# The last layer's loop over pairs of graphs, replaced by straight-line code for all eight graphs

## The diff under test

A new helper calls the same `step` functions in the same order for all 8 graphs, with the graph number always a constant of Python. The five calls of `walk` in the last layer become calls of it: SyncE, GpSimd, TensorE, ScalarE and VectorE. Layer 0 keeps `walk`.

```diff
+def walk_through(steps, lead, tail, step):
+    def at(k):
+        return (k // steps, k // steps % 2, k % steps) if 0 <= k < NB * steps else None
+
+    for n in range(-lead, NB * steps + tail):
+        b, st = (0, n) if n < 0 else (NB - 1, n - (NB - 1) * steps) if n >= NB * steps else divmod(n, steps)
+        step(lambda k, b=b: at(b * steps + k), st)
...
-            walk(sp, STEPS, 0, 15, step)
+            walk_through(STEPS, 0, 15, step)
...
-            walk(pool, STEPS, 0, 14, step)
+            walk_through(STEPS, 0, 14, step)
...
-            walk(pe, STEPS, 3, 9, step)
+            walk_through(STEPS, 3, 9, step)
...
-            walk(act, STEPS, 1, 8, step)
+            walk_through(STEPS, 1, 8, step)
...
-            walk(dve, STEPS, 2, 14, step)
+            walk_through(STEPS, 2, 14, step)
```

## The computation

```python
qkv = h @ W                       # h: (8, 1024, 128), W: (128, 384)
qkv = qkv.reshape(Bn, Nn, 3, H, HEAD_DIM).transpose(2, 0, 3, 1, 4)
q, k, v = (qkv[0], qkv[1], qkv[2])
mask = jnp.where(adj == 0, -jnp.inf, 0.0)
scores = jnp.einsum('bhid,bhjd->bhij', q, k) / np.sqrt(HEAD_DIM) + mask
attn = jax.nn.softmax(scores, axis=-1)
out = jnp.einsum('bhij,bhjd->bhid', attn, v)
out = out.transpose(0, 2, 1, 3).reshape(Bn, Nn, OUT_DIM)
x = _layernorm(x + out)
```

## The kernel as it stood

| | us |
|---|---|
| time, median of 3 (1536.36 to 1538.33) | 1536.39 |
| the profiled execution's own time | 1536.33 |
| its span | 1534.5 |
| TensorE matmul busy in the span | 1415.8 (92%) |
| VectorE busy | 1035.2 (67%) |
| ScalarE busy | 911.9 (59%) |
| GpSimd busy | 267.9 (17%) |

### Its profile

The page is one execution under the profiler, slowest core; times in us unless marked ns, Lnnn a source line. Parts: engine busy times, 40 slices in busy tenths (PEclk is TensorE's granted clock), DMA queues, the critical chain, the costliest instruction groups (busy, mean ns, idle before and its releaser), DMA issues. The chain is left out here.

```text
span 1534.5 us, 27803 instructions
## 1 busy us (share of the span) xinstructions
PE 1415.8 (92%) x9364; PEld 1100.4 (72%) x9364; DVE 1035.2 (67%) x2095; ACT 911.9 (59%) x1667; POOL 267.9 (17%) x406
## 2 busy tenths in 40 slices
PE   6999999979999999999589853899999999999997
PEld 4788888858888888888478432666666666666665
DVE  5988888943342242332378564789888898889897
ACT  3666666652141141232423556899998898889896
POOL 1244433310010010100180022011111111111112
PEclk9999999989999999999889975899999999999999
DMA  7000000000000000000000001352533334251510
GB/s 223 1 1 1 0 0 0 0 25 1 1 0 0 0 0 0 0 0 0 13 1 1 0 0 30 101 136 70 126 90 92 90 94 126 56 144 36 145 39 15
DMA packets 39939, 63.64 MB, mean 41 GB/s; under 512 B 4896, under 2 KB 22688, under 8 KB 39840
## 3 DMA queue, kind: packets, MB, share of 16 engines
q1 hardware_dynamic: 39456, 61.56, 15.4%
q10 hardware_dynamic: 384, 0.79, 0.2%
HBM read 39.26 MB, written 18.87 MB: 38 GB/s over the span
## 5 line engine op out<-in xcount | busy, mean ns | idle before, releaser
L1583 DVE CUSTOM_DVE_ANT_0 l_e_s<-l_pS,keep_neg_a 128x1024 f32<-128x1024 f32 x256 | 311.9, 1219 | 32.3 <-PE l_pS L1459 24.7
L1531 ACT ACTIVATE l_e_s<-l_e_s,l_rmin 128x1024 f32<-128x1024 f32 x256 | 296.3, 1157 | 15.0 <-DVE l_rmin L1583 14.5
L1442 PEld LDWEIGHTS l_pE<-keep_ident,l_e_s 128*128 128x128 f32 x2048 | 222.0, 141 | 97.3 <-issue 86.1
L1442 PE MATMUL l_pE<-keep_ident,l_e_s 128*128 128x128 f32 x2048 | 279.7, 280 | 8.5 <-issue 5.6
L679 PE MATMUL l_ps<-graph_a2t,l_n_hi 128*128 128x512 f32 x512 | 200.9, 392 | 4.4 <-DVE l_n_lo L802 4.4
L679 PE MATMUL l_ps<-graph_a2t,l_n_lo 128*128 128x512 f32 x512 | 200.3, 391 | 0.0
L1459 PE MATMUL l_pS<-l_k,l_q 128*128 128x512 f32 x512 | 192.7, 458 | 8.2 <-DMA l_q<-l_lo_s 8.2
L1539 ACT COPY l_et<-l_pE 128x512 f32<-128x512 f32 x256 | 148.9, 582 | 36.8 <-PE l_pE L1442 34.7
L1592 DVE COPY l_et<-l_pE 128x512 f32<-128x512 f32 x192 | 132.1, 688 | 16.7 <-PE l_pE L1442 15.7
L1473 PE MATMUL l_pV<-l_et,l_v_n 128*32 128x256 f32 x2048 | 136.4, 385 | 0.0
L140 POOL TENSOR_TENSOR l_ln_ve<-l_ln_mv,l_ln_consts 128x2 f32<-128x2 f32 x64 | 12.8, 200 | 673.4 <-DVE l_ln_mv L127 673.4
(11 more groups left out here) (219 smaller groups left out, 2524.9 us busy)
## 6 DMA issues: line engine op xcount, KB each, us to landing
l_k<-k_stage SPq DMA_DIRECT2D x28, 512.0 KB, 8.1
l_q<-q_stage SPq DMA_DIRECT2D x56, 256.0 KB, 5.0
keep_x_all<-in_x SPq DMA_DIRECT2D x8, 512.0 KB, 7.1
l_a_f<-in_adj SPq DMA_DIRECT2D x8, 512.0 KB, 9.4
out_x<-l_y SPq DMA_DIRECT2D x32, 128.0 KB, 1.8
k_stage<-l_hi_s SPq DMA_DIRECT2D x7, 512.0 KB, 2.6
k_stage<-l_lo_s SPq DMA_DIRECT2D x7, 512.0 KB, 3.6
q_stage<-l_hi_s SPq DMA_DIRECT2D x7, 512.0 KB, 2.6
```

The costliest lines, as they stand in the source:

```text
L1442: last = nc.tensor.transpose(pE[k][:, j * P:(j + 1) * P], e_s[:, st % 4, (4 * k + j) * P:(4 * k + j + 1) * P], keep.ident[:])
L1531: nc.scalar.activation(e_s[:, st % 4, :], e_s[:, st % 4, :], ACT.Exp, bias=rmin[:, st:st + 1], scale=-1.0, accum_out=rsum[:, st // 8, st % ...
L1583: nc.vector.tensor_tensor_reduce(out=e_s[:, st % 4, :], in0=pS[st % 2][:].rearrange("p a b -> p (a b)"), in1=keep.neg_a[:, 2 * ib + i2, :] ...
```

## Timing with the edit

The edit hardly moved the run time (-0.47%).

The straight-line kernel takes 1530.26 us (median of 6, 1528.73 to 1530.93), the kernel before 1536.38 us (median of 6, 1535.78 to 1538.33). The ratio is 0.9953, with a 95% interval of 0.9943 to 0.9964: 5.5 to 8.8 us faster. The profiled execution took 1528.73 us, the least of the six, where that of before took 1536.33 us.

What follows compares the result with a forecast made beforehand. TensorE was taken to set the pace in the last layer. Removing the excess of both turns back, 4.25 + 3.60 = 7.85 us, from 1536.39 us gave 1528.5 us, with a range of 1526.3 to 1531.5 us.

Steps and rivals of the forecast that it cites:

- the two turns: Last layer's loop over pairs of graphs, TensorE: turning back costs 4.25 + 3.60 = 7.85 us, which the change removes.
- All of it lies on TensorE: Last layer: the whole 7.85 us excess is TensorE's; nothing downstream can win it back, TensorE being full on both sides.
- The lowered clock makes the first turn dearer: First turn, last layer: granted clock fell to 0.88, making that turn dearer, 4.25 us against 3.60 us.
- Constants in place of registers give nothing: Last layer, away from the turns: cheaper waits gain nothing, since TensorE is already full within the loop and beyond its exit.
- Straight-line code may run each engine out of instructions: Rival, last layer: six pauses of 2.80 us replace two turns, so 1545 us; chance of slower by over 0.2%: 0.04.
- The start of the layer, the tail and the layers before stay as they were: Outside the turns: last layer's start, graph 7's tail and the three earlier layers were to stay unchanged.

## Afterwards

### Why the prediction was right

**The result.** I forecast 1528.5 us, 7.85 us less than before; measured were 1530.26 us and 6.1 us less, with an interval of 5.5 to 8.8 us. The direction was right, the two turns were the cause, and their price in the last layer was right.

**The main cause.** The loop over pairs of graphs turned back twice, and each turn stopped TensorE and VectorE because code had to be loaded again. Across the turns TensorE's work for a graph took 74.07 and 73.42 us instead of 69.82; without the loop it takes 69.83 us each time. In the two traces 7.77 us vanished between the V preparations of graph 0 and graph 6, against the 7.85 us that I had summed from the two long intervals. That it is the turn is in the trace of the kernel before: TensorE's two branches back took 4.09 and 4.08 us and the last one, which leaves the loop, 0.08 us. Instruction packets came on both instruction queues at the first turn, two and four in 12 us, where the kernel after had one and none. That it is the length of the body: the first layer's loop, with 892 instructions on TensorE, turned back in 0.24 and 0.22 us and the last layer's has 2,669; a loop over semaphore increments on TensorE cost 0.34 us more than the same increments in a row when the body had 1,024, and 5.01 us when it had 2,560. In the first case no instruction packet came in the second pass, in the second as many as in the first.

The Trainium skill, in "Runtime: NRT & Kernel Launch", section "Instruction fetch mechanics", says that an engine's instruction memory holds 2,048 instructions on TensorE and 512 on most other engines, that code is brought in strictly in sequence in pages of 256, and that a taken branch whose target is outside the current window of two pages must wait for that page to be fetched. The mechanism agrees with the traces. So do 2,048 for TensorE, where 1,024 and 1,142 instructions turned back in 0.2 us and 2,560 in 3.8 us, and 512 for VectorE as far as its body of 512 goes, which with its branch is over 512 and cost 4.42 us. Three things differ, and there the measurement decides. TensorE's cheap turns go back over four pages and more, not two. VectorE's code comes in packets of 128 instructions. And VectorE's real body of 455 instructions is under 512, yet its turns stopped it for 4.29 and 3.83 us.

**"All of it lies on TensorE."** Half right. TensorE did lose all the time, and its own pause was enough for it: with the loop on TensorE alone the kernel took 1538.15 us, as long as before. But its turn was not the only one that could set the loss. With the loop on all engines but TensorE the kernel took 1539.04 us, because VectorE stopped for 3.77 us and ScalarE and TensorE stood behind it. In the kernel before the two engines' pauses lay over each other, so the sum was right. Had the change straightened TensorE alone, a sum of this kind would have been wrong by the whole gain.

**"The lowered clock makes the first turn dearer."** Not shown. The first turn cost 0.65 us more than the second, and eight transposes at the lowered clock took 1.94 us instead of 1.07, but VectorE's stop was also 0.49 us longer there.

**"Constants in place of registers give nothing."** Right: between its turns the kernel before took 69.82 us for a graph with registers, and the kernel after takes 69.83 us with constants. A further kernel that kept the loop but ran its six graphs in a single pass took 1530.74 us; its trace has no register work left in the body, so it could not test this.

**"Straight-line code may run each engine out of instructions", 1545 us.** It did not. In the kernel after, TensorE is busy in all 14 us of both windows where the turns had been, and all intervals are 69.83 or 69.84 us. Nor had the loop's body been at hand: over the whole kernel 59 packets came on TensorE's instruction queue with the loop and 54 without it. Straight-line code is loaded ahead of its use; only a jump back beyond what is held is not.

**"The start of the layer, the tail and the layers before stay as they were."** This is the term that the median doesn't bear out to the last us. The two profiled executions differ by 7.6 us (1536.33 and 1528.73), the medians by 6.1. The same point of the program, the V preparation of graph 0, is reached at 1011.93 us in the earliest and 1015.11 us in the latest trace of this study, with the same work ahead of it. A scatter of 3 us from there is enough for the missing 1.7 us, but the slower runs of the kernel after left no trace here, so that this is where it went is argued, not shown.

### What to carry to other kernels

Before a loop is written out, look at its turns: measure the same landmark on the critical engine across a turn and away from it, and count the turns (passes less one). A pause marked "issue" on several engines at once, right where the body ends, is the sign; it was paid only where the body was long (here 455 instructions on VectorE and 2,560 or more on TensorE, but not 347 on ScalarE or 1,142 on TensorE). So shorten the body, or write it out. How long each engine's branch takes, or how soon its next instruction follows, shows which engines stop. Do it on every engine that is within a few us of the critical one: here either half of the engines alone kept the whole loss.

### What the runs showed of the hardware

- TensorE repeats 1,024 instructions without loading any, and a body of 1,142 turned back in 0.22 us; one of 2,560 had to be loaded again. For VectorE a body of 240 turned back in 0.30 us, one of 455 in 3.83 us or more; where in between the limit lies was not measured.
- VectorE's code comes in packets of half the size: one for every 128 increments on VectorE, for every 256 on TensorE.
- Two engines that stop at the same turn pay once: with TensorE alone in the loop the kernel took 1538.15 us, with all the others in it 1539.04 us, and with all five 1537.48 us.
- A semaphore increment takes 0.154 us on TensorE (384.69 - 69.83 us for 2,048) and 0.095 us on VectorE (167.49 - 69.83 us for 1,024).
- The first layer uses the same kind of loop with a body of 16 short steps, 892 instructions on TensorE and 240 on VectorE. Both its turns, at 134.6 and 207.4 us on TensorE, and its end lie in the window of 130 to 290 us of the kernel before, and no DMA queue moved a packet in it.
